# Moving two norm-weight multiplies from GpSimd to VectorE and cutting one level from each rounding chain

**Profiler page.** The page is one execution under the profiler, slowest core; times in us unless marked ns, Lnnn a source line. Parts: engine busy times, 40 slices in busy tenths (PEclk is TensorE's granted clock), DMA queues, the critical chain, the costliest instruction groups (busy, mean ns, idle before and its releaser), DMA issues.

```text
span 3261.6 us, 19827 instructions; the slowest of 8 cores (3247.3 to 3261.6 us)
## 1 busy us (share of the span) xinstructions
PE 1435.5 (44%) x4188; PEld 438.5 (13%) x4270; DVE 1597.5 (49%) x1611; ACT 786.8 (24%) x1164; POOL 266.6 (8%) x208
## 2 busy tenths in 40 slices
PE   1766566757576300000244553444544445444453
PEld 0122121212121100000011111111111111111110
DVE  2224343433434345551145666555665566655665
ACT  0010111110111000000044344344443344433442
POOL 0000000000000011010011111111101111111110
PEclk9877787778777655555566666667666667656675
DMA  3400000000000157778300010000100001000010
GB/s 83 155 13 0 10 20 10 19 10 20 10 19 7 59 177 225 267 254 197 69 11 23 17 23 22 21 23 17 23 22 22 22 17 23 23 22 21 17 23 26
DMA packets 203440, 166.46 MB, mean 51 GB/s; under 512 B 173625, under 2 KB 178490, under 8 KB 199227
## 3 DMA queue, kind: packets, MB, share of 16 engines
q1 hardware_dynamic: 186716, 82.34, 9.9%
q0 software_dynamic: 16608, 82.85, 8.3%
HBM read 100.09 MB, written 29.36 MB: 40 GB/s over the span
## 4 chain that ended last, share of the span: by engine, by line
DVE 36%; issue 14%; PEldq 13%; DMA 12%; ACT 9%; SPq 8%; PEld 3%; POOLq 2%; DVEq 2%; ACTq 1%
PEldq L175 12%; DVE g2s L882 11%; DMA wqf<-w 7%; DVE Pb L656 5%; SPq L1009 5%; DVE d2s L885 3%; POOLq L175 2%; ACT d2s L875 2%; DVE xq2o L888 2%; DVE f2s L872 2%; DMA xq2Tc<-xq2o 1%; SPq L837 1%; DVE wqb L804 1%; SPq L830 1%; DVE st_mu L510 1%
## 5 line engine op out<-in xcount | busy, mean ns | idle before, releaser
L1018 PE MATMUL yc<-wq2T,xq2Tc 128*128 128x512 bf16 x1004 | 425.4, 537 | 391.5 <-DMA xq2Tc<-xq2o 376.4
L980 PE MATMUL pj<-wq1T,xq1T 128*128 128x512 bf16 x1003 | 317.1, 445 | 509.0 <-DMA xq1T<-xq 461.9
L882 DVE SCALAR_TENSOR_TENSOR g2s<-d2s,g2s 128x1024 bf16<-128x1024 bf16 x368 | 453.0, 1231 | 45.2 <-issue 1.9
L1038 POOL TENSOR_TENSOR t2f<-t2f,nw2r 128x1024 f32<-128x1024 f32 x64 | 161.9, 2529 | 1240.1 <-ACTq L175 1240.1
L1018 PEld LDWEIGHTS yc<-wq2T,xq2Tc 128*128 128x128 bf16 x1024 | 118.2, 120 | 686.7 <-issue 680.8
L980 PEld LDWEIGHTS pj<-wq1T,xq1T 128*128 128x128 bf16 x1024 | 99.5, 105 | 739.4 <-issue 676.7
L1043 DVE TENSOR_REDUCE st_amx<-t2f 128x1 f32<-128x1024 f32 x64 | 78.1, 1220 | 206.3 <-POOLq L175 197.7
L934 ACT ACTIVATE t<-xp 128x1024 f32<-128x1024 bf16 x16 | 16.9, 1056 | 542.1 <-PEq L175 471.6
L875 ACT ACTIVATE d2s<-f2s 128x1024 bf16<-128x1024 bf16 x64 | 67.6, 1056 | 310.1 <-DVEq L175 310.1
L598 PE MATMUL pj<-Wg,xnT 128*128 128x512 bf16 x279 | 109.2, 556 | 75.4 <-DVEq L175 74.6
L598 PE MATMUL yc<-Wg,xnT 128*128 128x512 bf16 x562 | 135.5, 380 | 3.7 <-issue 0.2
(11 more groups left out here) (181 smaller groups left out, 1955.5 us busy)
## 6 DMA issues: line engine op xcount, KB each, us to landing
wqf<-w POOLq DMA_DIRECT2D x64, 512.0 KB, 3.9
wqf<-w POOLq DMA_DIRECT2D x16, 2048.0 KB, 11.8
wf<-W_in SPq DMA_DIRECT2D x8, 1536.0 KB, 7.1
xr<-x_own POOLq DMA_DIRECT2D x16, 512.0 KB, 4.1
sc_wq<-wqb SPq DMA_DIRECT2D x32, 256.0 KB, 2.1
sc_wq<-wqb SPq DMA_DIRECT2D x8, 1024.0 KB, 5.0
xq2Tc<-xq2o SPq DMA_TRANSPOSE x512, 2.3
out<-outb SPq DMA_DIRECT2D x16, 512.0 KB, 2.8
```

The lines of the kernel that those rows point to most:

```text
L882: tn = sch.op("vector", (lambda lv: lambda e: e.scalar_tensor_tensor(gbuf[:, 0:width], dbuf[:, 0:width], 0.5 + lv, gbuf[:, 0:width], OP.is ...
L980: (lambda ss, dc, h: lambda e: e.matmul(pshalf("pj", h), xq1T[:, dc * 128:(dc + 1) * 128], wq1T[dc][:, ss * 1024 + h * 512: ss * 1024 + (h ...
L1018: (lambda k, q, oc, kb: lambda e: e.matmul(pshalf("yc1", oc), xq2Tc[kb][:, q * 128:(q + 1) * 128], wq2Tc[k * 8 + q][:, oc * 512:(oc + 1) * ...
L1038: tt2 = sch.op("gpsimd", (lambda k: lambda e: e.tensor_tensor(t2f[:, k * 1024:(k + 1) * 1024], t2f[:, k * 1024:(k + 1) * 1024], nw2r[:, k ...
```

**Starting point.**

| | before |
|---|---|
| median of 3 runs | 3267.47 us (3264.03 to 3274.86) |
| profiled execution: its time; span of its slowest core | 3263.1 us; 3261.6 us |
| PE, DVE, ACT, POOL busy | 44%, 49%, 24%, 8% of the span |
| chain that ended last, largest shares | DVE 36%, issue 14%, PE weight-load queue 13%, DMA 12%, ACT 9%, SyncE queue 8% |
| of it, one line | DVE L882 (the levels) 11%, DVE L885 (sign multiply) 3% |
| 2000 to 2200 us: DVE, PE, ACT, POOL busy | 121.42, 90.00, 82.78, 24.35 us |

**Task.**

```python
def rmsnorm(x, w):
    v = jnp.mean(jnp.square(x), axis=-1, keepdims=True)
    return x * jax.lax.rsqrt(v + EPS_NORM) * w
def activation_quant(x):
    scale = 127.0 / jnp.clip(jnp.max(jnp.abs(x), axis=-1, keepdims=True), EPS_Q, None)
    return jnp.clip(jnp.round(x * scale), -128, 127) / scale
def bitlinear(x, norm_w, w):          # w is quantized to -1, 0, 1 times a scale
    return jnp.einsum('bsd,hd->bsh', activation_quant(rmsnorm(x, norm_w)), weight_quant(w))
h = bitlinear(x, norm1_w, w1)         # 1024 -> 4096
h = act_scale * jnp.square(jax.nn.relu(h)) + act_bias
y = bitlinear(h, norm2_w, w2)         # 4096 -> 1024
```

**Change tried.**

```diff
-        tt1 = sch.op("gpsimd", (lambda xpb: lambda e: e.tensor_tensor(
+        tt1 = sch.op("vector", (lambda xpb: lambda e: e.tensor_tensor(
             t1[:], xp_t[xpb][:], nw1r[:], OP.mult))(xpb),
-            (tss, tok_xpl, tok_nw1r), "Q")
+            (tss, tok_xpl, tok_nw1r), "V")
...
                                 (tm1, tt1, F("xq1"), F(f"it{itp[0]}")),
-                                levels=4)
+                                levels=3)
...
             (Sst[tp_]["tok_t2"][k], Sst[tp_]["tm2"], F(f"it{itp[0]}"),
-             F(f"xq2o{k % 2}")), levels=6)
+             F(f"xq2o{k % 2}")), levels=5)
...
-        tt2 = sch.op("gpsimd", (lambda k: lambda e: e.tensor_tensor(
+        tt2 = sch.op("vector", (lambda k: lambda e: e.tensor_tensor(
             t2f[:, k * 1024:(k + 1) * 1024],
             t2f[:, k * 1024:(k + 1) * 1024],
             nw2r[:, k * 1024:(k + 1) * 1024], OP.mult))(k),
-            (tss2, tok_nw2r if t == 0 else None), "Q")
+            (tss2, tok_nw2r if t == 0 else None), "V")
```

**Estimate beforehand.** Bound: last-stage chain through VectorE's quantization of chunks 0 to 2, DMAs, matmuls, ScalarE, GpSimd's multiply. -5.4 - 3.3 + 1.35 - 1.9 = -9.2 us a tile; 139 plus 8 off 3267 gives 3120 us, 8 in 10 between 3095 and 3165.

**Effect.** Run time went down by 4.5%.

| | before | after |
|---|---|---|
| median of 8 runs | 3264.47 us (3261.75 to 3274.86) | 3120.53 us (3116.1 to 3124.64) |
| ratio, 95% interval | | 0.9553, 0.9542 to 0.9565 |
| span of the slowest core in the profile | 3261.6 us | 3115.3 us |
| mean distance of tiles in the last stage | 100.10 us | 90.69 us |

The last line is read from the timeline: the start of the subtraction (L872) of chunk 0 in the sixteenth round less that in the first, over 15. 15 x (100.10 - 90.69) = 141.1 us; the head of the program up to the first such start is 2.1 us shorter (1683.61 for 1685.71 us), the tail behind the last one 3.1 us. Together that is the spans' 146.3 us, so 141.1 of it lies in these fifteen rounds. The eight cores agree: their tile distances were 99.65 to 100.10 us before and 90.35 to 90.74 after.

What follows compares the result with a forecast made beforehand.

Steps and rivals of the forecast that it cites:

- The levels (one VectorE pass each) on the path: Last stage, quantization of chunks 0 to 2 and the input: one level fewer each, about 1.34 us, 5.4 us a tile.
- The sign multiply: Chunks 1 and 2, last stage: with GpSimd empty, 0.69 us instead of 2.34, 3.3 us a tile off the path.
- VectorE's own multiply: Moved multiply, estimated 1.25 plus 0.1 us: chunk 0's delays chunk 2 by 1.35 us, chunk 1's and 2's fall behind the path.
- Chunk 3's and the input's multiply: Moved to VectorE, replacing GpSimd's 2.20 us plus hand-over: about 0.95 us saved each, 1.9 us a tile together.
- Chunk 3's VectorE work: Last stage: it ends well before the multiply that the chain waits for, so savings there are hidden; no size given.
- The edges: First and last partial rounds of the last stage: about 8 us gained beyond the fifteen full tiles' 139 us.
- The rival: VectorE's float32 multiply takes about 2.86 us, slow sign multiplies stay: ends slower, near 3370 us; slower was given 0.03.
- The milder rival: Another wait, such as chunk 0's transposes freeing chunk 2's buffer, takes over after part of the gain: 3165 us.

**Why the prediction was right.**

Forecast: 3120 us from 3267, by 9.2 us a tile. Measured: 3120.53 us from 3264.47, ratio 0.9553 (0.9542 to 0.9565), by 9.4 us a tile. The main cause: the path of the last stage runs through VectorE's rounding of chunks 0 to 2 and of the input, and through the norm multiplies of chunk 3 and of the input, and both parts of the change shorten it. Fifteen tiles at 9.41 us are 141 of the 146 us by which the profiled span fell. With the levels cut alone the kernel gained 7.0 us a tile (ratio 0.9659), with the multiplies moved alone 3.8 (ratio 0.9813).

That the time was met to 1 us is in part luck: the gain was forecast at 147 us and measured at 143.9, and the kernel before, put at 3267 us, took 3264.47, which makes up for most of the difference.

A faster TensorE is not the cause. Its mean granted clock over the slowest core's span was 0.676 before and 0.689 after, a mix of its two levels (1.2 and 2.4 GHz). But the part of the path that DMA and TensorE fill, from the end of chunk 2's quantization to ScalarE's first step on the fourth hidden chunk, took 20.04 us a tile before and 19.72 after, and across the eight cores 19.57 to 20.08 and 19.54 to 19.99: about 0.3 us of the 9.4.

- *The levels (one VectorE pass each) on the path, 1.34 us each, four of them a tile.* Right. Five passes took 6.60 us before, four take 5.26 us. From chunk 0's start to chunk 1's, where nothing but a level changed, the time fell from 12.23 to 10.84 us, by 1.39.
- *The sign multiply, the last pass but one of a chunk's rounding, is slow because of GpSimd's multiply.* Right, and shown from both sides: with no GpSimd multiply all 64 take 0.69 us (before, 42 of the 64 were longer, most of them 2.34). Idle GpSimd multiplies of the same size, put back for chunks 0 and 1 with nobody waiting for them, lengthened one two-input VectorE pass each and cost 1.25% of the time, 41 us.
- *VectorE's own multiply costs 1.25 us, and of the first three chunks' only chunk 0's is on the path.* Right: 1.225 us. From chunk 1's start to chunk 2's, a level and a delay go and a multiply comes: forecast -1.34 - 1.65 + 1.35 = -1.64 us, measured 15.28 to 13.65, -1.63.
- *Chunk 3's and the input's multiply, 0.95 us gained each.* Right: for the input, from the start of ScalarE's sum of squares to the start of VectorE's maximum it took 3.65 us before (2473.51 to 2477.16) and 2.70 after (2487.10 to 2489.80), 0.95 less. With the two levels and the delay that belong to the same stretch, from chunk 2's start to the next tile, -6.2 us were forecast; measured 72.59 to 66.20, -6.4.
- *Chunk 3's VectorE work ends well before the multiply that the path waits for, so savings there are hidden.* The sum holds, but the margin is thin, since the output step needs chunk 3 as well. Chunk 3's matmuls, whose ends the profile models, were over only 0.2 to 2.5 us before the output step in the 15 full rounds of the kernel before, 1.5 on average (after: 0.2 to 4.4, 1.8 on average). From the end of chunk 2's rounding to the end of chunk 3's the time fell from 15.2 to 14.1 us, with a level and a delay less and chunk 1's multiply more, so that chunk 3 kept pace with the path.
- *The edges, 8 us.* The head of the program and its tail gave 2.1 + 3.1 = 5.2 us in the profile, of which the head's part is less than cores of one kernel differ by.
- *The rival, VectorE's float32 pass as slow as GpSimd's 2.86 us.* It fell: 1.224 to 1.227 us for all 64. The Trainium skill has, on the page "VectorE: DVE Perf Modes", section "The TRN2 errata", (N+151)/0.96 ns for a float32 tensor_tensor add, from which I estimate 1.224 us for 1024 elements; the trace agrees, with 1.225 for the multiply.
- *The milder rival, another wait that takes over part of the gain, such as chunk 0's transposes, which free a buffer for chunk 2.* It did not take over, but it lies close by. ScalarE's cast of chunk 2, which waits for those transposes, ended 1.9 to 3.8 us before VectorE's first pass of chunk 2 before the change, and 0.1 to 1.6 us after it. And in 3 of the 15 full rounds the output step now waits for chunk 3's matmuls, 1.2 to 2.0 us:

```profile
2391.45 1.28 DVE L1093 SCALAR_TENSOR_TENSOR outb<-yc,st_k,xp 128x1024 f32<-128x1024 f32 x1 [1.19 <-PEq L175]
```

The sum held for the whole change, but its terms can't be bought one by one. The forecast gave the levels 5.4 us and the moves 3.8. Alone, the levels brought 7.0, since the last pass of chunk 2's shorter quantization is over or running when GpSimd's multiply starts, and escapes the delay by itself. On top of the levels the moves bring 93.09 - 90.69 = 2.4 us a tile. With the multiplies of chunks 0 to 2 left on GpSimd and the other two moved, the kernel was about 18 us slower than with all of them moved (ratio 0.9607). Some 0.4 us a tile of that lie in chunk 1, where the delay is back and costs more than chunk 0's multiply, and 0.9 behind chunk 2's start, where the delay fell on chunk 3 and the output step waited for it.

**What to carry to other kernels.**

An operation on GpSimd that runs beside VectorE isn't free because it is on another engine, as these runs show: look for VectorE instructions of one line that come in two durations, and for what GpSimd was doing at the long ones. Such a delay belongs to the meeting of two instructions, not to one of them, so it moves when the schedule does; price the whole change along the new order, and don't add up what its parts bring alone. When one path is shortened, look at the margin of the next one up to the step that takes its result (here chunk 3's matmuls and the output step) before calling its work hidden.

**What the runs showed of the hardware.**

A multiply of 128x1024 float32 values by bfloat16 weights takes 2.12 us on GpSimd when VectorE is idle and 1.225 us on VectorE. Where they meet, they take turns: in the run with the levels cut alone GpSimd's multiply was issued at 2373.40 us, VectorE's running two-input pass ended at 2373.89, and GpSimd's ended at 2375.87, 1.98 us later; the next VectorE pass, of 1.23 us, took 2.94. In the run with idle multiplies the same happened with a float32 multiply of VectorE in the second place (2.88 us for 1.23). All passes that were seen lengthened have two tensor inputs, and they have different types and speeds (bfloat16 at 0.69 and 1.23 us, int32 with bfloat16 at 1.23, float32 with bfloat16 at 1.23). The maximum over a chunk, with one input, took 1.219 to 1.221 us in all 64 of its runs before, but there it always waits for a GpSimd multiply first, so that shows little. One pass with a single input was seen beside a GpSimd multiply: a cast of 128x512 (L859) started 0.5 us before the end of the first input multiply of the kernel before and took 0.692 us, like its seven others (0.691 to 0.692), and GpSimd's multiply took 2.11 as usual. It reads from PSUM, so it does not settle whether the number of inputs or the memory matters.

The Trainium skill says on the page "SBUF — State Buffer", sections "Who interferes with whom" and "Summary: rules for kernel authors", that a VectorE instruction with two SBUF inputs contends with a GpSimd instruction that reads SBUF, and that the later one is fully blocked until the first has ended. The traces agree to within about 0.15 us: in the example GpSimd's multiply, 2.12 us alone, ended 1.98 us after the pass before it, and VectorE's next pass, 1.23 us alone, ended 1.08 us after GpSimd's. A lengthened pass took 1.3 to 2.0 us more, 1.65 to 1.73 in most cases. They also show what follows in a chain of short VectorE passes: GpSimd waits only for the pass that is running and then goes ahead of the next one (1.98 us from the end of the pass to its own).
